# Value products in four column groups, latent keys from stationary weights, and respaced key projections in a perceiver block

### What does this kernel compute?

```python
# cross attention, 16 heads of 32; the query and output linear layers are quantised to 8 bits
k = (cond @ wk.T + bk).reshape(B, L, H, D).transpose(0, 2, 1, 3)
v = (cond @ wv.T + bv).reshape(B, L, H, D).transpose(0, 2, 1, 3)
scores = jnp.einsum('bhnd,bhld->bhnl', q, k) * inv_sqrt_d + mask[:, None]
attn = jax.nn.softmax(scores, axis=-1)
o = jnp.einsum('bhnl,bhld->bhnd', attn, v)
return _w8a8_linear(o.transpose(0, 2, 1, 3).reshape(B, N, C), wo, bo)
...
# latent attention, 16 heads of 128 (+ 64 for the rotary part)
kv_c = x @ Wkd.T + bkd
q_c = x @ Wqd.T + bqd
k_cnt = (kv_c @ Wku.T + bku).reshape(b, s, H, DH)
v = (kv_c @ Wvu.T + bvu).reshape(b, s, H, DH)
q_cnt = (q_c @ Wqu.T + bqu).reshape(b, s, H, DH)
```

### What does the change do?

Each value product of four heads becomes 32 matmuls of 32 stationary columns in four column positions, where it was 16 of 64 in two; the result has 64 columns instead of 128, so `ot`, the transposes back and the final scaling shrink too. The latent keys are computed with the weights stationary, straight into transposed form, without the copy and the transposes. Key projections 29, 30 and 31 and their evacuations move later, `lo(6)` behind `pt_evac(6)`, and `hi(7)` behind `pt_evac(11)`.

```diff
-            return proj if w >= 11 and w % 2 else tps
+            return proj if w >= 13 and w % 2 else tps
...
-                copy(ot[i % 2], pvp[:, P * (i % 4):P * (i % 4 + 1)]).then_inc(ot_r, 1)
+                copy(ot[i % 2], pvp[:, S * (i % 4):S * (i % 4 + 1)]).then_inc(ot_r, 1)
...
             ot_evac(3)
+
+            pt_evac(8)
             k_hi(29)
-
-            pt_evac(8)
-            k_hi(30)
             pt_evac(9)
             exp_pair(10)
-            k_hi(31)
+            k_hi(30)
             exp_pair(11)
             ot_evac(4)
 
+            pt_evac(10)
+            k_hi(31)
+            pt_evac(11)
             hi(7)
-            pt_evac(10)
-            pt_evac(11)
...
-                act.wait_ge(up_mm, n + 1)
-                if n >= 2:
+                act.wait_ge(up_mm, n - 3)
+                if n >= 6:
                     act.wait_ge(up_t, n - 1)
                 copy(stage[n % 2], up_ps[n % 2]).then_inc(up_nat, 1)
...
-            for j in range(4):
-                up_stage(j)
             value_evac(0)
...
-                link(nc.vector.reciprocal(rsum[:, r], rsum[:, c]))
+                pairs = lg[0:S, b, :].rearrange("p (j two) -> p j two", two=2)
+                for t in range(2):
+                    nc.vector.reciprocal(pairs[:, j0:j1, t], rsum[S * t:S * (t + 1), b * NPAIR + j0:b * NPAIR + j1]).then_inc(rs_inv, 1)
+                v.wait_ge(rs_inv, 2 * (b + (j0 > 0) + 1))
                 v.wait_ge(ot_mm, b * 4 + j1 // 2)
-                for t in range(2):
-                    rr = slice(S * t, S * (t + 1))
-                    nc.vector.tensor_tensor(o4[S * b:S * (b + 1), j0:j1, t, :], pv4[rr, j0:j1, t, :],
-                                            rsum[rr, r].unsqueeze(2).to_broadcast([S, j1 - j0, XD]),
-                                            ALU.mult).then_inc(o_done, 1)
+                c = slice(2 * XD * j0, 2 * XD * j1)
+                nc.vector.tensor_tensor(ob[S * b:S * (b + 1), c].rearrange("p (h d) -> p h d", d=XD),
+                                        misc[0:S, c].rearrange("p (h d) -> p h d", d=XD),
+                                        lg[0:S, b, 2 * j0:2 * j1].unsqueeze(2).to_broadcast([S, 2 * (j1 - j0), XD]),
+                                        ALU.mult).then_inc(o_done, 1)
...
             k_low(26)
-            lo(6)
 
             reduce_half(4, 0)
             pt_evac(6)
+            lo(6)
             k_low(27)
             reduce_half(4, 1)
             pt_evac(7)
             k_low(28)
-            k_low(29)
 
             reduce_half(5, 0)
             pt_evac(8)
-            k_low(30)
+            k_low(29)
             reduce_half(5, 1)
             pt_evac(9)
-            k_low(31)
+            k_low(30)
             attend_out(0, 0, NPAIR)
             scale_row(1)
 
             reduce_half(6, 0)
             pt_evac(10)
+            k_low(31)
             pt_evac(11)
...
                 for t in range(8):
-                    for h2 in range(2):
-                        last = nc.tensor.matmul(pvp[64 * h2:64 * (h2 + 1), P * g:P * (g + 1)],
-                                                vbuf[b][:, t, P * g + 64 * h2:P * g + 64 * (h2 + 1)],
-                                                ptbuf[h2][:, P * t:P * (t + 1)], start=t == 0, stop=t == 7)
+                    for h in range(4):
+                        d = slice(XD * h, XD * (h + 1))
+                        last = nc.tensor.matmul(pvp[d, S * g:S * (g + 1)], vbuf[b][:, t, P * g + XD * h:P * g + XD * (h + 1)],
+                                                ptbuf[h // 2][:, P * t + S * (h % 2):P * t + S * (h % 2 + 1)],
+                                                start=t == 0, stop=t == 7, tile_position=(0, XD * h))
                 last.then_inc(pv_mm, 1)
...
-                nc.tensor.transpose(misc[:, P * (i % 4):P * (i % 4 + 1)], ot[i % 2], ident[:, :]).then_inc(ot_mm, 1)
+                nc.tensor.transpose(misc[0:S, P * (i % 4):P * (i % 4 + 1)], ot[i % 2], ident[:, :]).then_inc(ot_mm, 1)
...
             values(3)
-            part(29)
 
             pe.wait_ge(k_lo, 12)
             scores(5, 0)
             p_transposes(8)
             back(3)
-            part(30)
+            part(29)
             scores(5, 1)
             p_transposes(9)
-            part(31)
+            part(30)
             pe.wait_ge(v_out, 16)
             values(4)
 
-            pe.wait_ge(k_lo, 16)
+            pe.wait_ge(k_lo, 14)
             scores(6, 0)
             p_transposes(10)
             back(4)
+            part(31)
             p_transposes(11)
             scores(6, 1)
             values(5)
 
+            pe.wait_ge(k_lo, 16)
             scores(7, 0)
...
+            def key_up(j):
+                if j >= 2:
+                    pe.wait_ge(up_out, j - 1)
+                for i in range(HG):
+                    d = slice(512 * j + P * i, 512 * j + P * (i + 1))
+                    last = mm3(tps[j % 2][:, P * i:P * (i + 1)], split(where[WKU_Q], lambda t: t[:, d]),
+                               split(cT, lambda t: t[:, 0, :]), True, True)
+                last.then_inc(up_t, 1)
+
             wait_item(WKU_Q)
             for j in range(4):
-                if j >= 2:
-                    pe.wait_ge(up_nat, j - 1)
-                last = mm3(up_ps[j % 2], split(cT, lambda t: t[:, 0, :]),
-                           split(where[WKU_Q], lambda t: t[:, 512 * j:512 * (j + 1)]), True, True)
-                last.then_inc(up_mm, 1)
-                if j:
-                    up_transposes(j - 1)
+                key_up(j)
...
-                if j == 0:
-                    up_transposes(3)
```

More of the change, by code:

```diff
@@ L129, in build @@
         small = sb("small", [P, 64])
-        ot = [tmp[:, P * i:P * (i + 1)] for i in range(2)]
+        ot = [tmp[:, P * i:P * i + S] for i in range(2)]
         pick = [small[:, 40 + i:41 + i] for i in range(2)]
-        rsum = sb("rsum", [P, 32])
+        rsum = sb("rsum", [P, 16])
         nmax = sb("nmax", [P, 32])
@@ L194, in build @@
         proj_mm, k_out, v_out = sem("proj_mm"), sem("k_out"), sem("v_out")
-        ot_r, ot_mm = sem("o_transposed_out"), sem("o_back_mm")
+        rs_inv, ot_r, ot_mm = sem("row_sums_inverted"), sem("o_transposed_out"), sem("o_back_mm")
         k_lo, q_hi, w_scaled, pick_set = sem("k_low_out"), sem("q_high"), sem("w_scaled"), sem("pick_set")
@@ L259, in build @@
         freed = [(proj_mm, n) for n in (last_c[0], last_k, last_v, last_c[1], last_c[2], last_c[3])]
-        freed += [(down_mm, 1), (kr_mm, 1), (kr_mm, 2), (qr_mm, 1), (qr_mm, 2), (up_mm, 4), (vu_mm, 4)]
-        freed += [(up_mm, 5 + j) for j in range(4)] + [(wo_mm, j + 1) for j in range(4)]
+        freed += [(down_mm, 1), (kr_mm, 1), (kr_mm, 2), (qr_mm, 1), (qr_mm, 2), (up_t, 4), (vu_mm, 4)]
+        freed += [(up_mm, 1 + j) for j in range(4)] + [(wo_mm, j + 1) for j in range(4)]
         block = ctx.enter_context(nc.Block())
@@ L887, in attend_out @@
             def attend_out(b, j0, j1):
-                c = slice(b * NPAIR + j0, b * NPAIR + j1)
-                r = slice(16 + b * NPAIR + j0, 16 + b * NPAIR + j1)
                 v.wait_ge(e_done, b * NPAIR + j1)
-                link(nc.vector.reciprocal(rsum[:, r], rsum[:, c]))
+                pairs = lg[0:S, b, :].rearrange("p (j two) -> p j two", two=2)
+                for t in range(2):
+                    nc.vector.reciprocal(pairs[:, j0:j1, t], rsum[S * t:S * (t + 1), b * NPAIR + j0:b * NPAIR + j1]).then_inc(rs_inv, 1)
+                v.wait_ge(rs_inv, 2 * (b + (j0 > 0) + 1))
                 v.wait_ge(ot_mm, b * 4 + j1 // 2)
-                pv4 = misc[:, :].rearrange("p (j two d) -> p j two d", j=NPAIR, two=2)
-                o4 = ob[:, :].rearrange("p (j two d) -> p j two d", j=NPAIR, two=2)
-                for t in range(2):
-                    rr = slice(S * t, S * (t + 1))
-                    nc.vector.tensor_tensor(o4[S * b:S * (b + 1), j0:j1, t, :], pv4[rr, j0:j1, t, :],
-                                            rsum[rr, r].unsqueeze(2).to_broadcast([S, j1 - j0, XD]),
-                                            ALU.mult).then_inc(o_done, 1)
+                c = slice(2 * XD * j0, 2 * XD * j1)
[3 more added lines that the diff above has]
+                                        ALU.mult).then_inc(o_done, 1)
             reduce_half(0, 0)
@@ L962, in _ @@
             cut = 2 * XD * (NPAIR - 2)
-            v.wait_ge(o_done, 4)
+            v.wait_ge(o_done, 2)
             link(nc.vector.tensor_reduce(small[:, 54:55], ob[:, 0:cut], AX.X, ALU.max, apply_absolute_value=True))
@@ L967, in _ @@
             attend_out(1, NPAIR - 2, NPAIR)
-            v.wait_ge(o_done, 6)
+            v.wait_ge(o_done, 3)
             link(nc.vector.tensor_reduce(small[:, 55:56], ob[:, cut:D], AX.X, ALU.max, apply_absolute_value=True))
@@ L1308, in p_transposes @@
                     if w:
-                        pe.wait_ge((pt_a, pt_d)[c], w - 1 if w >= 11 else w)
```

(15 more changed lines are left out.)

### What does the profiler show before the change?

The page is one execution under the profiler, slowest core; times in us unless marked ns, Lnnn a source line. Parts: engine busy times, 40 slices in busy tenths (PEclk is TensorE's granted clock), DMA queues, the critical chain, the costliest instruction groups (busy, mean ns, idle before and its releaser), DMA issues.

```text
span 343.2 us, 5177 instructions
## 1 busy us (share of the span) xinstructions
PE 324.2 (94%) x1988; PEld 273.5 (80%) x1988; DVE 257.9 (75%) x400; ACT 202.5 (59%) x287; POOL 27.6 (8%) x46
## 2 busy tenths in 40 slices
PE   8999999999999899979999798988899999999995
PEld 8878778778777677668876697778799999999993
DVE  2799834655353736746689989789999999999984
ACT  4636533134335427741467688466687987978871
POOL 1200000000011000542200200121000000000000
PEclk9999999999999999999999999999999999999999
DMA  6999301300004200231984579474589899899000
GB/s 198 411 373 286 125 2 31 125 0 1 2 0 124 92 2 0 94 125 40 343 303 157 169 275 386 182 258 172 218 317 395 326 390 370 323 392 365 24 2 31
DMA packets 17544, 63.71 MB, mean 186 GB/s; under 512 B 2128, under 2 KB 2256, under 8 KB 15600
## 3 DMA queue, kind: packets, MB, share of 16 engines
q1 hardware_dynamic: 16832, 61.02, 48.2%
q0 software_dynamic: 688, 2.36, 2.3%
HBM read 63.11 MB, written 0.26 MB: 185 GB/s over the span
## 4 chain that ended last, share of the span: by engine, by line
PE 70%; DVE 19%; ACT 5%; issue 3%; DMA 2%; POOL 0%; DVEq 0%; ACTq 0%; POOLq 0%
PE proj L1179 10%; PE proj L1181 9%; PE proj L1180 9%; PE pvp L1613 6%; DVE hl L738 5%; PE pvp L1323 4%; PE sps L1301 4%; PE tps L1311 3%; PE sps L1179 3%; PE sps L1181 3%; PE pvp L1617 3%; PE sps L1180 3%; ACT hl L442 2%; PE pvp L1237 2%; DMA raw<-in_wqu 2%
## 5 line engine op out<-in xcount | busy, mean ns | idle before, releaser
L442 ACT ACTIVATE hl<-raw 128x2048 fp32r<-128x2048 f32 (+3 forms) x39 | 55.8, 1431 | 22.3 <-PE proj L1181 11.5
L442 ACT ACTIVATE hl<-area 128x1408 fp32r<-128x1408 f32 (+2 forms) x39 | 52.3, 1370 | 4.7 <-PE tps L1181 4.7
L1179 PE MATMUL proj<-hl 128*128 128x512 f32 x128 | 52.2, 408 | 0.1
L1181 PE MATMUL proj<-hl 128*128 128x512 f32 x128 | 50.0, 391 | 0.0
L1180 PE MATMUL proj<-hl 128*128 128x512 f32 x128 | 49.9, 390 | 0.0
L1071 DVE TENSOR_TENSOR hl<-area,hl 128x1408 fp32r<-128x1408 f32 x26 | 42.0, 1614 | 1.1 <-ACT hl L442 1.1
L738 DVE TENSOR_TENSOR hl<-raw,hl 128x2048 fp32r<-128x2048 f32 (+1 forms) x17 | 35.6, 2094 | 3.2 <-ACT hl L442 3.2
L1179 PEld LDWEIGHTS proj<-hl 128*128 128x128 f32 x128 | 24.1, 188 | 6.7 <-DVE keys_b L820 1.2
L1181 PEld LDWEIGHTS proj<-hl 128*128 128x128 f32 x128 | 24.0, 188 | 5.3
L1180 PEld LDWEIGHTS proj<-hl 128*128 128x128 f32 x128 | 24.1, 188 | 4.4
L1179 PE MATMUL sps<-hl,yTh 128*128 128x352 f32 (+1 forms) x76 | 26.6, 350 | 1.0 <-DVE hl L1071 1.0
(11 more groups left out here) (266 smaller groups left out, 695.7 us busy)
## 6 DMA issues: line engine op xcount, KB each, us to landing
area<-in_w1r SPq DMA_DIRECT2D x12, 704.0 KB, 6.1
area<-in_w3r SPq DMA_DIRECT2D x12, 704.0 KB, 7.5
area<-in_w2r SPq DMA_DIRECT2D x7, 768.0 KB, 4.6
raw<-in_wom SPq DMA_DIRECT2D x4, 1024.0 KB, 4.8
raw<-in_ctx SPq DMA_DIRECT2D x3, 1024.0 KB, 13.0
raw<-in_wqu SPq DMA_DIRECT2D x4, 768.0 KB, 4.3
raw<-in_w2r SPq DMA_DIRECT2D x4, 768.0 KB, 5.0
raw<-in_w1r SPq DMA_DIRECT2D x4, 704.0 KB, 5.9
```

The lines of the kernel that those rows point to most:

```text
L442: return nc.scalar.activation(o, i, ACT.Copy)
L1179: nc.tensor.matmul(o, w[0], m[0], start=start, stop=False)
L1181: return nc.tensor.matmul(o, w[0], m[1], start=False, stop=stop)
```

### How long did it take before?

| | before |
|---|---|
| time, median of 3 runs | 345.39 us (345.17 to 345.41) |
| time of the profiled execution | 345.47 us |
| its span | 343.2 us |
| TensorE busy | 324.2 us (94%) |
| VectorE busy | 257.9 us (75%) |
| ScalarE busy | 202.5 us (59%) |
| chain that ended last | PE 70%, DVE 19%, ACT 5%, issue 3%, DMA 2% |

### Faster or slower?

Faster: a run takes 2.3% less time than it did.

| | before | after |
|---|---|---|
| time, median | 345.39 us (345.17 to 345.41) | 337.25 us (337.23 to 337.47) |
| ratio to before | | 0.9767 (95% interval 0.975 to 0.9784) |
| span of the profiled execution | 343.2 us | 335.0 us |
| TensorE busy | 324.2 us | 318.0 us |
| VectorE busy | 257.9 us | 257.9 us |

The kernel became 8.14 us faster, 2.3%.

A forecast was written before the change was run, and what follows sets the result against it. TensorE was taken to set the pace through cross attention, VectorE from the latent key projections on. The terms +0.5 - 1.4 - 0.4 - 0.6 = -1.9 us gave 343.5 us, range 338.5 to 347.0 us.

The forecast's parts named there:

- a floor from weight loads: Value product: a 128-column weight load sets a floor of about 107 to 112 ns, a 64-column load about 55 ns.
- +0.5 us: Eight value products: 27 to 33 ns a record, between 1.6 us less and 1.6 us more; 0.5 us more taken.
- The rival that came true: Value product: loads into different column groups overlap, half of 1.90 us each, eight save 7.6 us, near 336 us; no separate chance.
- the tail: End of the kernel: smaller evacuations, turns back and the single scaling take perhaps 0.4 us off.
- The gap before the scores of the fifth step: TensorE's wait before score matmuls, mostly for the row minimum: moved low half and spread projections take 1.4 us off.
- The key stage: Latent keys by stationary weights: dropping ScalarE's staging and the transposes gains 0.6 us, VectorE's wait there.
- 48 matmuls of 128 columns: Latent keys on TensorE: they replace 12 of 512, at load-bound 0.11 us each, 5.3 us in all, hidden by VectorE's work.

### Why was the prediction wrong?

**What made the kernel faster.** The main cause is the shorter value product: with it alone the kernel took 339.80 us against 345.33 us, 5.5 of the 8.1 us, and with it alone undone 343.35 us against 337.25 us, 6.1 us. One product fell from 1.90 to 1.03 us because each record streams 64 columns where it streamed 128. Moving the low half is worth about 1.5 us (338.74 us with it undone), the stationary key weights about 0.5 us (337.76 us with them undone). These three prices, each the cost of taking one part out of the whole change, already make 8.1 us; nothing is left over for the respaced projections, but no run undoes them by themselves, and each price is uncertain by some 0.2 us. The 0.6 us between 5.5 and 6.1 us are a part of the product's gain that comes only in company with the other parts; which of them it needs stays open.

**The step that failed: a floor from weight loads.** The prediction read a floor of about 107 to 112 ns per 128-column load from two kinds of records, those of the gate (the small product of the experts, 16 streamed columns) and those of warm-up matmuls (128 streamed columns). It scaled the floor to 55 ns for 64 columns, found the product at 59 ns a record, and concluded that a load sets its pace. Since the change loads the same 2048 columns, it gave the eight products +0.5 us. They gave 7.0 us less. The scaling took for granted that loads into different column positions run one behind the other. They do not. The same 64-column loads, streaming 64 columns and not 128, ran in 1.08 us a product; the 32-column loads, streaming 128 columns, ran in 1.89 us. Halving or doubling the streamed columns moved the product by 0.8 us or more, and loads of 32 columns in four positions in place of 64 in two by 0.05 us at most:

| product | records x positions | streamed columns | measured | per record of one position |
|---|---|---|---|---|
| before | 32 in 2 | 128 | 1.90 us | 119 ns |
| after | 64 in 4 | 64 | 1.03 us | 64 ns |
| 64-column loads, half the stream | 32 in 2 | 64 | 1.08 us | 67 ns |
| 32-column loads, full stream | 64 in 4 | 128 | 1.89 us | 118 ns |

The last column is the product's time over the 16 records that each position gets. With 64 columns fewer it is 51 to 54 ns shorter, 0.80 to 0.85 ns a column, which is two cycles at 2.4 GHz (the granted clock was 1.0 in all four). At two cycles the stream takes 107 ns or 53 ns, and 11 to 14 ns are left over. A third and fourth position at work beside the first two add nothing to it. The warm-up matmuls could not have told a load from a stream: their 112 ns are also what 128 columns at two cycles take, with 5 ns more. Of the rows that the prediction used, only the gate's show a load at its floor.

**What the trace of before would have said.** The fault could be seen without a chip. The timeline of the kernel before (start us, length us, engine) at its second product:

```profile
91.98 0.27 PE L1323 MATMUL pvp<-area 128*64 128x128 f32 x1
91.99 0.14 PEld L1323 LDWEIGHTS pvp<-area 128*64 128x64 f32 x1
91.99 0.27 PE L1323 MATMUL pvp<-wint,area 128*64 128x128 f32 x1
91.99 0.14 PEld L1323 LDWEIGHTS pvp<-wint,area 128*64 128x64 f32 x1
...
92.09 0.27 PE L1323 MATMUL pvp<-area 128*64 128x128 f32 x1
92.10 0.14 PEld L1323 LDWEIGHTS pvp<-area 128*64 128x64 f32 x1
92.10 0.27 PE L1323 MATMUL pvp<-wint,area 128*64 128x128 f32 x1
92.10 0.14 PEld L1323 LDWEIGHTS pvp<-wint,area 128*64 128x64 f32 x1
```

The records come in pairs: both positions load at the same moment and stream at the same moment, and the next pair follows 0.11 us later. Loads in line would stand 55 ns apart. The mean of 59 ns hid the pairs; it is half of one step of a pair and no interval that occurs. The steps are those of the streamed 128 columns. The timeline of the kernel after shows the same with a finer step:

```profile
90.98 0.23 PE L1321 MATMUL pvp<-area 128*32 128x64 f32 x2
90.98 0.12 PEld L1321 LDWEIGHTS pvp<-area 128*32 128x32 f32 x2
90.99 0.23 PE L1321 MATMUL pvp<-wint,area 128*32 128x64 f32 x2
91.00 0.12 PEld L1321 LDWEIGHTS pvp<-wint,area 128*32 128x32 f32 x2
...
91.04 0.23 PE L1321 MATMUL pvp<-area 128*32 128x64 f32 x2
```

Four records start together, and the next four 0.06 us later. The Trainium skill ("TensorE: Matmul & The Clock Gate", section "The mechanism") says in its list that a load overlaps matmuls in flight only when the row group differs, though its text also lets a load into a background weight buffer go ahead. Here all records use all 128 rows and differ only in their columns, and the loads overlap, two of them at 91.99 us with matmuls in flight; the measurement decides against the rule of the list. The same page's "Measured speedup vs the span model" gives 2.38 times for three column tiles of 512 streamed columns; no run here has three.

**The rival that came true.** The prediction named overlapping loads as a surprise, at half of 1.90 us a product, 7.6 us less and 336 us; measured were 7.0 us less in the products and 337.25 us. Its mechanism was right, and its size was close by a guess: the half was not worked out from the streamed columns. It stood outside the sum and outside the range of 338.5 to 347.0 us. With the measured 7.0 us in place of the +0.5 us, the prediction's sum gives 336.0 us, 1.2 us too fast: the products' saving does not pass whole and the tail gave nothing, as told below.

**Points that held.** The gap before the scores of the fifth step was put at 1.4 us for both re-orderings; the low half alone, put back, cost 1.5 us. The key stage was put at 0.6 us, from VectorE's 0.6 us of waiting; undone, it cost 0.5 us. The chain now runs along TensorE's matmuls there for 2.9 us, so that VectorE's work hides them only just (it waited 0.1 us). The forecast that 48 matmuls of 128 columns take 0.11 us each was met too. The chain of waits of the kernel after shows them (start us, length us):

```profile
172.35 0.11 PE tps L1177
172.46 0.11 PE tps L1178
172.57 0.11 PE tps L1176
172.68 0.11 PE tps L1177
```

Here, with loads of all 128 columns, the floor of 0.11 us is there. The operands of these matmuls are rounded (fp32r), and each is one record: with 512 streamed columns it takes 0.23 us, and a quarter of that would be 0.06 us. So the gate's rows were read rightly for full-width loads and wrongly carried over to narrow ones.

**The tail.** The smaller evacuation was mean 217 ns after, where it was 274 ns, but the 0.4 us foreseen for the tail do not show. From the start of the seventh product to that of the output product it was 12.2 us before and 11.0 us after, 1.2 us less, while two shorter products alone are worth 1.7 us.

**Why 7.0 us of shorter products are not 7.0 us of time.** With the product alone changed, 5.5 us came off. The first three products are on TensorE's own chain, and the fourth started 2.7 us earlier: their saving passes whole. In the last steps the chain went over to VectorE (copies of probabilities and row minima, up to 136.1 us) and then to ScalarE: exponentials and the high half of a weight piece (1.80 us) stand in its order ahead of the copy that the seventh product needs. So that product started only 4.4 us earlier, where six shorter products were worth 5.2 us, and the output product of cross attention 5.6 us earlier, where eight were worth 7.0 us. With all parts together, ScalarE still holds the last steps, where the chain of the kernel after reads:

```profile
132.43 1.80 ACT hl L442
134.23 0.49 ACT area L511
...
135.16 1.26 ACT area L511 x3
...
137.09 1.80 ACT hl L442
138.89 0.49 ACT wint L442
...
140.32 1.10 PE pvp L1321 x64
```

Both high halves of weight pieces (L442 writing `hl`) now lie on the path, where the kernel before had one. The 7.65 us reached by the end of cross attention are less than the 7.0 us of the products and the 1.4 us of the gap together. This account is read from the chains; no run moved the high halves or the exponentials to price them.

### What carries over to other kernels?

When matmuls are packed side by side in column positions, count time per position: here one fp32 record cost its streamed columns at two cycles each plus 11 to 14 ns, with a load of 32 or of 64 columns, and four positions of 32 columns with 64 streamed took 0.54 of the time of two positions of 64 with 128 streamed. Before a mean interval is called a floor, look at the single start times: records that come in pairs at the same instant are parallel, and the step between pairs is what has to be explained. A price read from records in which two causes would take equally long, as 128 columns loaded and 128 streamed, belongs to neither. A piece shortened on the critical engine pays in full only as far as the next engine keeps up, so read which engine holds the last steps before summing over all of them.

### What did the runs show of the hardware?

- Loads of 32 or 64 columns into different column positions overlap: 64 loads of 32 columns with their matmuls in 1.03 us, 16 ns each, though one load is recorded with 110 ns; 32 loads of 64 columns in 1.08 us, 34 ns each, though one is recorded with 138 ns. In the kernel before, the two loads of a pair start at the same moment (91.99 us).
- Full-width loads do not gain from a short stream: a 128-column load with 128 streamed columns stood every 0.11 us in the key product, as the gate's did with 16 streamed columns. The Trainium skill ("TensorE: Matmul & The Clock Gate", section "LDWEIGHTS (loading the stationary operand)") gives columns over 1.2 in ns, 107 ns for 128 columns; the 0.11 us agree. For loads of 32 columns in four positions that rule would give 27 ns a record, and the trace has 16 ns: it holds for a load by itself, and not for the sum over positions.
